# Moving all query, key and value projections of the next sequence out of the attention steps and into the tail beside the experts

**Profiler page.** The page is one execution under the profiler, slowest core; times in us unless marked ns, Lnnn a source line. Parts: engine busy times, 40 slices in busy tenths (PEclk is TensorE's granted clock), DMA queues, the critical chain, the costliest instruction groups (busy, mean ns, idle before and its releaser), DMA issues. The chain is left out here.

```text
span 4688.3 us, 92884 instructions
## 1 busy us (share of the span) xinstructions
PE 3858.5 (82%) x35913; PEld 2592.0 (55%) x35913; DVE 2542.9 (54%) x5727; ACT 2196.9 (47%) x4976; POOL 1248.8 (27%) x1743
## 2 busy tenths in 40 slices
PE   4888889788888878889788897888978788898876
PEld 2555556465555555555555564655656555555545
DVE  4555465555645555465555655556555564655544
ACT  2545355454544535455354554545545354554532
POOL 2232322313222132322323222132221322223210
PEclk9989889899898988989898898888989889998986
DMA  2000000000000000000000000000000000000000
GB/s 60 1 6 2 8 2 1 8 2 8 2 5 5 2 8 2 8 2 1 8 2 8 2 1 8 2 8 2 1 9 2 8 2 6 4 1 6 2 3 3
DMA packets 32352, 25.46 MB, mean 5 GB/s; under 512 B 4368, under 2 KB 30544, under 8 KB 31856
## 3 DMA queue, kind: packets, MB, share of 16 engines
q1 hardware_dynamic: 31856, 18.72, 1.4%
HBM read 14.52 MB, written 4.19 MB: 4 GB/s over the span
## 5 line engine op out<-in xcount | busy, mean ns | idle before, releaser
L538 ACT ACTIVATE ATT<-PS,NMX 128x512 f32<-128x512 f32 x1024 | 694.9, 683 | 764.9 <-DVE NMX L758 763.3
L758 DVE TENSOR_REDUCE NMX<-PS 128x1 f32<-128x512 f32 x1024 | 656.5, 683 | 418.7 <-PE PS L987 417.8
L987 PE MATMUL PS<-QKT 64*128 64x512 f32 x2048 | 660.4, 728 | 155.2 <-issue 113.8
L994 PEld LDWEIGHTS PS<-ID,ATT 128*128 128x128 f32 x4096 | 481.7, 150 | 436.4 <-issue 411.4
L1035 PE MATMUL PS<-ATT,VE 128*64 128x128 f32 x8192 | 613.0, 297 | 4.0 <-ACT ATT L559 4.0
L994 PE MATMUL PS<-ID,ATT 128*128 128x128 f32 x4096 | 609.7, 296 | 0.3
L1035 PEld LDWEIGHTS PS<-ATT,VE 128*64 128x64 f32 x8192 | 490.9, 149 | 79.0 <-issue 45.3
L622 ACT ACTIVATE WATT<-WATT 128x512 f32<-128x512 f32 x256 | 161.6, 631 | 665.2 <-DVE WATT L863 422.7
L481 POOL COPY RECB<-REC 128x512 f32<-128x512 f32 x128 | 78.6, 614 | 1418.7 <-DVE REC L763 1418.7
L559 ACT ACTIVATE ATT<-PS 128x512 f32<-128x512 f32 x800 | 444.7, 602 | 0.0
L779 DVE TENSOR_REDUCE SS<-SQ 128x5 f32<-128x320 f32 x256 | 124.5, 486 | 428.9 <-ACT VE L551 260.5
(11 more groups left out here) (194 smaller groups left out, 6436.1 us busy)
## 6 DMA issues: line engine op xcount, KB each, us to landing
X<-in_x SPq DMA_DIRECT2D x32, 256.0 KB, 2.8
out<-X1B SPq DMA_DIRECT2D x16, 256.0 KB, 2.2
WQKV<-in_wqkv SPq DMA_DIRECT2D x1, 768.0 KB, 4.7
WG<-in_wg_t SPq DMA_DIRECT2D x1, 576.0 KB, 5.4
WU<-in_wu_t SPq DMA_DIRECT2D x1, 576.0 KB, 6.4
WD<-in_wd_t SPq DMA_DIRECT2D x1, 576.0 KB, 7.7
WO<-in_wo_t SPq DMA_DIRECT2D x1, 512.0 KB, 5.3
W<-in_w SPq DMA_DIRECT2D x2, 256.0 KB, 4.0
```

Of the source, the lines that this page charges most:

```text
L538: act.activation(PR[:, u % NP, :], PS[:, plan.bank("scores", u), :], ACT.Exp, bias=NMX[:, u:u + 1], accum_out=SUM[:, u:u + 1]).then_inc(s. ...
L758: dv.tensor_reduce(NMX[:, u:u + 1], PS[:, plan.bank("scores", u), :], AX.X, ALU.max, negate=True).then_inc(s.neg_max, 1)
L987: pe.matmul(PS[:, banks[half], :], QKT[rows, g % 2, j % 2, t * P:(t + 1) * P], QKT[rows, g % 2, 2, :], start=True, stop=True).then_inc(s.s ...
L994: last = pe.transpose(PS[:, bank, k * P:(k + 1) * P], PR[:, v % NP, k * P:(k + 1) * P], ID[:, :])
```

**Timings so far.**

- time, median of 3 (lowest to highest): 4690.24 us (4687.67 to 4693.96)
- profiled execution: its own time, span: 4690.14 us, 4688.3 us
- PE busy (matmul): 3858.5 us, 82%
- DVE busy: 2542.9 us, 54%
- ACT busy: 2196.9 us, 47%
- GpSimd (POOL) busy: 1248.8 us, 27%
- mean granted TensorE clock: 0.899 of full
- one full pass of the loop: 288.2 us (first scores at 1695.3 and 1983.5 us)
- score maximum L758, mean of one: 683 ns, 1024 of them
- probability copy on ACT L559, mean of one: 602 ns, 800 of them
- sum of squares on DVE L779, mean of one: 486 ns, 256 of them
- rms power on POOL L456, mean of one: 1181 ns, 256 of them

**Computes.**

```
block 1, attention:  q = x Wq^T (16 heads of 64), k = x Wk^T, v = x Wv^T (4 groups of 64)
                     q, k = rms_norm then rotary turn;  scores = q k^T over all 512 keys
                     attn = softmax(scores);  y = (attn v) Wo^T          (no scale, no mask)
block 1, experts:    xn = layernorm(x); 16 experts of width 64, 4 of them per token by a
                     sigmoid router, and a shared one: silu(xn G^T) * (xn U^T) D^T
block 1, out:        x1 = x + silu(experts) * y
block 2:             windowed attention with 16 heads of 8 (windows of 64, blended), a GELU
                     network, and a gated network of width 352 in blockwise FP4
```

**Modification.** All 16 projection tiles of sequence b+1 are made in the tail of the pass of sequence b, one in each of 16 slots, the first nine beside the expert chunks; none is left in the attention steps. The buffers of keys, queries (QKT) and values (VE) hold four groups and not two. The normed, transposed sequence has a second copy (XNA), and the norm is made in step 27 and on. Of the rotary turn the last addition goes from POOL to DVE. The probability copies alternate between ACT and DVE (32 each in a pass; before 50 and 14). The tail has 20 slots, not 16. Within the slots some pieces change their order, and the down projection uses the bank of the context.

```diff
 def evac_on_act(u):
-    return u % 4 != 1 or u >= DVE_EVACS
+    return u % 2 == 0
...
-NORM = TAIL + 1
-MOE = {TAIL + 1 + c: c for c in range(NCH + 1)}
-NEXT = TAIL + 1 + NCH + 1
-PROJ = {GS_ * (g - 1) + at: NT * g + t for g in range(1, KV) for t, at in enumerate((1, 2, 3, 4))}
-PROJ_NEXT = {NEXT + t: NT * KV + t for t in range(NT)}
-DOWN = {NEXT: (0, 1), NEXT + 1: (2, 3)}
-OUTP = {NEXT + 2: (0, 1), NEXT + 3: (2, 3)}
-LOGIT = NEXT + 3
+NORM, XTURN = 27, 30
+FIRST = TAIL + 1
+MOE = {FIRST + c: c for c in range(NCH + 1)}
+PROJ = {FIRST + p: p for p in range(KV * NT)}
+TURN = {n + 2: p for n, p in PROJ.items()}
+DOWN = {FIRST + 11: (0, 1), FIRST + 12: (2, 3)}
+ROUTED = FIRST + 13
+LOGIT = FIRST + 16
+OUTP = {FIRST + 17: (0, 1), FIRST + 18: (2, 3)}
...
-SLOTS_A = NEXT + NT + 3
+SLOTS_A = FIRST + KV * NT + 4
...
-        QKT = sb("QKT", [P, 2, REP // 2 + 1, S])
-        VE = sb("VE", [P, 2, NT, DH])
...
+        QKT = sb("QKT", [P, KV, REP // 2 + 1, S])
+        VE = sb("VE", [P, KV, NT, DH])
...
GpSimd, one tile:
-                                pool.wait_ge(s.rope_parts, plan.tiles(p))
-                                qk = T1[:, i, 0:GH, :]
-                                ch.link(pool.tensor_tensor(qk, qk, T2[:, i, :, :], ALU.add))
-                                pool.wait_ge(s.rstd_qk, plan.tiles(p))
-                                ch.link(pool.tensor_tensor(T1[:, i, GH:GH + 1, :], qk[:, REP:GH, :],
+                                pool.wait_ge(s.rope_parts, p + 1)
+                                qk = T1[:, p % 3, 0:GH, :]
+                                pool.wait_ge(s.rstd_qk, p + 1)
+                                ch.link(pool.tensor_tensor(T1[:, p % 3, GH:GH + 1, :], qk[:, REP:GH, :],
                                                            wide(RS[:, i, REP:GH], DH), ALU.mult))
...
VectorE, one tile:
+                                ch.put(dv.tensor_tensor(T1[:, p % 3, 0:GH, :], ps.rearrange("p (h d) -> p h d", d=DH),
+                                                 COS[:, t, :, :], ALU.mult))
+                                ch.link(dv.tensor_tensor(T2.rearrange("p h (c d) -> p h c d", c=2),
                                                  ps.rearrange("p (h c d) -> p h c d", c=2, d=DH // 2)[:, :, ::-1, :],
+                                                 SIN[:, t, :, :].rearrange("p h (c d) -> p h c d", c=2), ALU.mult))
+                                dv.tensor_tensor(T1[:, p % 3, 0:GH, :], T1[:, p % 3, 0:GH, :], T2, ALU.add)\
                                     .then_inc(s.rope_parts, 1)
...
TensorE, behind the value products and ahead of the expert chunk of the slot:
+                            if n in plan.proj:
+                                p = plan.proj[n]
+                                g, t = p // NT, p % NT
+                                if p == 0:
+                                    pe.wait_ge(s.xt_ready, 1)
+                                bank = take("proj", p)
+                                pe.matmul(PS[:, bank, 0:GW], XNA[:, t * P:(t + 1) * P], WQKV[:, g, :],
+                                          start=True, stop=True).then_inc(s.proj_psum, 1)
```

More of the change, by code:

```diff
@@ L104, in __init__ @@
         self.main, self.ahead = main, ahead
-        self.proj = {**(PROJ if main else {}), **(PROJ_NEXT if ahead else {})}
-        self.turn = {n + (2 if p < NT * KV else 3): p for n, p in self.proj.items()}
-        self.before = NT if main else NT * KV
+        self.proj = PROJ if ahead else {}
+        self.turn = TURN if ahead else {}
         self.uses = uses = []
         for n in range(SLOTS_A):
+            if main and n in SUMS:
+                uses.append(("sums", SUMS[n]))
+            if ahead and n == XTURN:
+                uses.append(("xn", 0))
             if main and n < STEPS:
@@ L126, in __init__ @@
                     uses.append(("expand", MOE[n]))
[L127 to L130, removed]
+            if n in self.turn:
+                uses.append(("turned", self.turn[n]))
             if ahead and n == LOGIT:
                 uses.append(("logits", 0))
+            if main and n == min(OUTP):
+                uses.append(("attn", 0))
     def bank(self, kind, i):
         return BR[self.uses.index((kind, i)) % len(BR)]
[L137 to L144, removed]
 LEAD = 12
@@ L151 @@
 XQ_AT = (1, 3, 4, 9, 11, 12)
-DVE_EVACS = 56
 FH_PARTS = 2
@@ L527, in layer0 @@
                         for n in range(SLOTS_A):
-                            if plan.ahead and n == NEXT:
+                            if plan.main and n in SUMS:
+                                k = SUMS[n]
+                                act.wait_ge(s.sums_psum, k + 1)
+                                act.activation(CXT[:, k, :], PS[:, plan.bank("sums", k), :], ACT.Copy)\
+                                    .then_inc(s.sums_copied, 1)
+                            if plan.ahead and n == XTURN:
                                 act.wait_ge(s.xt_psum, 1)
-                                if plan.main:
-                                    act.wait_ge(s.up_psum, NCH + 1)
-                                act.activation(XNT[:, :], PS[:, plan.bank("xn", 0), :], ACT.Copy).then_inc(s.xt_ready, 1)
+                                act.activation(XNA[:, :], PS[:, plan.bank("xn", 0), :], ACT.Copy).then_inc(s.xt_ready, 1)
+                                if not plan.main:
+                                    act.activation(XNT[:, :], PS[:, plan.bank("xn", 0), :], ACT.Copy)
                             i = n if plan.main else -LAG_O - 1
@@ L560, in layer0 @@
                                         .then_inc(s.pt_by_act, 1)
[L561 to L565, removed]
-                            yield MID
[L567 to L575, removed]
+                            yield MID
+                            if n in plan.proj:
+                                p = plan.proj[n]
+                                i = p % 2
+                                bank = plan.bank("proj", p)
+                                act.wait_ge(s.proj_psum, p + 1)
+                                if p >= 2:
+                                    act.wait_ge(s.sumsq, p - 1)
+                                act.activation(SQ[:, i, :, :],
+                                               PS[:, bank, 0:GH * DH].rearrange("p (h d) -> p h d", d=DH), ACT.Square)
+                                g = p // NT
+                                if plan.main:
+                                    act.wait_ge(s.pv_psum, GU // 2 * (g + 1))
+                                act.activation(VE[:, g, p % NT, 0:DH], PS[:, bank, GH * DH:GW], ACT.Copy)\
+                                    .then_inc(s.v_ready, 1)
                             if plan.main and n == TAIL:
@@ L592, in layer0 @@
                                         .then_inc(s.weights_copied, 1)
-                            if plan.main and n == NEXT + 2:
+                            if n in plan.turn:
+                                p = plan.turn[n]
+                                g, t = p // NT, p % NT
+                                act.wait_ge(s.turned_psum, p + 1)
+                                if plan.main:
+                                    act.wait_ge(s.s_psum, GU * (g + 1))
+                                act.activation(QKT[:, g, :, t * P:(t + 1) * P],
+                                               PS[:, plan.bank("turned", p), 0:3 * P].rearrange("p (h s) -> p h s", h=3),
+                                               ACT.Copy).then_inc(s.turned_copied, 1)
+                            if plan.main and n == ROUTED:
                                 act.wait_ge(s.moe_psum, 1)
-                                act.activation(GSIL[:, :, :], PS[:, plan.bank("routed", 0), :]
+                                act.activation(GSIL[:, :, :], PS[:, BO, :]
                                                .rearrange("p (t h) -> p t h", t=NT), ACT.Silu).then_inc(s.moe_silu, 1)
@@ L943, in freed @@
                         elif kind == "proj":
-                            pe.wait_ge(s.rope_parts, plan.tiles(i))
+                            pe.wait_ge(s.rope_parts, i + 1)
                         elif kind == "gate":
@@ L955, in freed @@
                         elif kind == "turned":
-                            pe.wait_ge(s.turned_copied, plan.tiles(i))
+                            pe.wait_ge(s.turned_copied, i + 1)
                         elif kind == "weights":
@@ L978, in layer0 @@
                         for n in range(SLOTS_A):
+                            if plan.main and n in SUMS:
+                                j = SUMS[n]
+                                pe.wait_ge(s.sums_spread, j + 1)
+                                bank = take("sums", j)
+                                for t in range(NT):
+                                    last = pe.transpose(PS[:, bank, t * P:(t + 1) * P], RECB[:, t * P:(t + 1) * P], ID[:, :])
+                                last.then_inc(s.sums_psum, 1)
```

(76 more changed lines are left out.)

78 lines of the change are left out of this document (33 added, 45 removed).

**Predicted.** The prediction took the attention steps to be bound by the round through four banks. 20 us saved in each of 14 full passes, with the edge passes, gave 4690 - 280 - 38 - 9 + 36 = 4403, stated as 4415 us, range 4280 to 4570.

**Outcome.** The kernel now needs 8.3% less time.

The changed kernel took 4304.47 us (median of four runs, 4299.16 to 4306.93); the kernel before, on the same chip, 4692.1 us. The ratio is 0.9172, with a 95% interval from 0.9156 to 0.9188: 388 us or 8.3% less.

The account below looks back on a forecast made before the run.

Parts of the forecast that it names:

- What bounds the steps: Attention steps: no engine is full; scores, maximum, exponential, transposition and copy through four banks bound them; a tile adds two users.
- 43 us a pass from the step rates: Attention steps: about 10 steps of a pass at 5.6 us instead of 9.9 save 43 us.
- The discount to 38 us: Attention steps: 38 us taken instead of 43, for block 2's start and 18 more DVE copies of 0.68 us.
- block 2's start: First attention steps: block 2's start also slows them, one ground for taking 38 us instead of 43.
- The tail, 18 us more a pass: Tail: twelve more tiles make it 68 us, 20 more; perhaps 2 come back, so 18 is set against the steps' 38.
- won back from block 2's end: End of a pass: the 9 us in which block 2 alone ended it give perhaps 2 us back.
- The passes at the edges: Opening pass, making 16 tiles and not 4, loses about 36 us; first attention pass saves 9, last some 38.
- The other side: Steps and tail: block 2 and clock cause slow steps, 15 us saved, tail 28 us longer; about 4890 us; slower: 0.07.
- The clock's share: Attention steps: the clock drops with the gaps that a projection tile's delay makes; no size given.

**Why the prediction was right, and which sizes were off.**

**The main cause.** The kernel became 388 us faster because twelve projection tiles a pass left the attention steps. With the tiles left out of the kernel before and nothing else changed, the steps of a full pass (one that runs block 2 as well; there are 14) took 166.0 us instead of 211.7, and the kernel 3980.8 us instead of 4686.6. The largest part of those 45.7 us came of TensorE waiting, and not of the tiles' work: a tile took the next bank of a ring of four, which held the scores of the same step, so TensorE stood until their exponential was done, and held up the value product and block 2 behind it. The tiles' matmuls alone cost 6.3 us a pass when they took no turn in the ring; with their turns in the ring, in the old place, 38.5; what ScalarE, VectorE and GpSimd did for the tiles added 7.2.

**What bounds the steps: right.** The prediction named the round through the four banks, and said that a tile puts two more users into it and its chain into ScalarE's and VectorE's order. Both are there, and they overlap. The turns in the ring cost 32.2 us a pass where TensorE's matmuls were the tiles' only work, and the three other engines' work then added 7.2. With the tile's matmuls moved behind the value product, where the turns cost only 7.8, the three engines' work cost 19.3 (steps of 199.4 us with it and 180.1 without). So moving the whole tile within the step gave only 12.3 us, and taking out the other engines' work only 7.2, of the 45.7 that both together cost. In the first attention pass, where block 2 doesn't run, the tiles cost 28.8 us: banks of their own took away 13.1 of them.

**43 us a pass from the step rates: the product right, partly by luck.** The prediction compared steps of about 9.9 us with steps of 5.6 us in one pass and multiplied the difference of 4.3 by ten steps. Leaving the tiles out gave 45.7, but otherwise made up. In the mean of the 14 full passes the twelve steps with a projection took 8.3 us, and 5.6 without the tiles: 2.7 less in each, 32.4 together. Another 13.3 came from the steps behind them, in most of which a tile is turned (transposed). Nor does block 2 put the same work into each step, as the prediction had it: with the tiles left out, the steps still took from 3.5 to 8.5 us, while most steps of the first attention pass, without block 2, took 3.4.

**The discount to 38 us: wrong size.** The steps saved 43.6 us in a full pass. The discount stood for block 2's start and for 18 more probability copies on VectorE. Three measured terms make up the saving: the tiles -45.7, the sums ahead of the scores -4.9 (with them put back behind the scores the changed kernel took 4371.7 us in place of 4304.5), and the even split of the copies between ScalarE and VectorE +5.1 (with the old split it took 4231.9 us). Added they are -45.5; the 1.9 that this misses by is not attributed. The prediction named no gain from the sums' order at all. Of the discount's two grounds, the cost of the split is there, and the sums' gain, which it left out, makes up for it; for block 2's start no run shows a cost to the saving.

**The tail, 18 us more a pass: right.** It was 18.1, 73.2 to 91.3 us. From its first matmul for tiles or experts to the last turn of a tile the tail of one pass took 68.7 us, for which the prediction had 68; the same stretch before took 48.1. There the ring shows again. In the kernel after, PE's timeline beside the expert chunks:

```profile
1783.51 0.52 PE L1049 MATMUL PS<-ID,ATT 128*128 128x128 f32 x3 [0.43 <-DVE ATT L783]
...
1787.35 0.52 PE L1049 MATMUL PS<-ID,ATT 128*128 128x128 f32 x3 [0.53 <-DVE ATT L783]
...
1791.47 0.52 PE L1049 MATMUL PS<-ID,ATT 128*128 128x128 f32 x3 [0.82 <-DVE ATT L783]
```

These are slots of 3.8 and 4.1 us, and each turn of a tile waits for the rotary addition of a later tile, whose bank it takes. The even fit of 18 is partly luck: two microseconds were booked as won back from block 2's end, and in fact the order of the ends turned around. Before, block 2 ended 11.6 us behind block 1; now VectorE's timeline has block 2's last operation at 1842.99 us and block 1's last 6 us later:

```profile
1842.99 0.69 DVE L920 TENSOR_TENSOR X1B<-X1B,XLP 128x512 f32<-128x512 f32 x1
...
1849.17 0.69 DVE L806 TENSOR_TENSOR X<-X,GSIL 128x512 f32<-128x512 f32 x1
```

**The passes at the edges: direction right.** The opening lost 31.2 us (forecast 36), the first attention pass won 7.1 (forecast 9), the last one won 42.0 in its steps (forecast 38). From its last step to the end it won another 7.3 us, which the prediction did not have and no run was made for.

**The sum.** 4415 us was forecast and 4304 measured, near the lower end of 4280 to 4570. The prediction added its terms up to 4403; they give 4399 (4690 - 280 - 38 - 9 + 36). Of the 110 us of miss, 78 are the 5.6 us a pass in the discount, 14 times; 16 are the rounding up from 4399; 11 the last pass and its end, 5 the opening, and the first attention pass took 2 back. The remaining 2 are the difference between medians and the two profiled executions. The other side, with steps held by block 2 and the clock and a tail of 28 us more, needed a saving of 15 us in the steps, and those came to 43.6.

**The clock's share.** The prediction said that the clock drops with the gaps, and put no size on it. With the tiles' matmuls in the ring, and none of the other engines' work for them, the granted clock over the steps of the 14 full passes was 0.93 in the mean, without their turns 0.98, for the same matmuls; before and after the change it was 0.91 and 0.96. In the ring the clock was at its lower level (0.5) from 1449.0 to 1452.4 us, behind a wait of 2.03 us that ended at 1448.1; sixteen matmuls of the value product took 1.95 us there, and 1.07 a step later at 1.0. This is TensorE's timeline of that kernel, with the window that shows the clock (the 0.50) below it:

```profile
1448.12 0.91 PE L1025 MATMUL PS<-WQKV,XNT 128*128 128x384 f32 x2 [2.03 <-ACT ATT L539]
...
1450.60 1.95 PE L1042 MATMUL PS<-ATT,VE 128*64 128x128 f32 x16
...
1458.63 1.07 PE L1042 MATMUL PS<-ATT,VE 128*64 128x128 f32 x16
```

```profile
1449.00:1452.40 3.40, 3.40 (x37) 2.82 (x35) 0.00 (x0) 1.31 (x3) 0.00 (x0) 0.50 0.02 5
```

So a wait costs more than its length. The 32.2 us of the turns divide, in the mean of the 14 full passes, into 15.8 us in which TensorE was idle and 16.3 in which it was busy longer with the same matmuls. It was busy at the lower level for 30.0 us of a pass's steps in the ring and 5.7 without. At the rates above, twice the time for the same matmuls, these 24 us cost some 12 more than at the upper level (an estimate); about 4 of the busy time are not attributed. In the same way TensorE was busy at the lower level for 38.2 us of the steps of the kernel before, 8.8 with the tiles left out and 13.2 after the change, so by the same estimate some 12 of the 43.6 us that the steps won came by way of the clock. It isn't the whole: the first attention pass had a clock of 0.99 before and after, and its steps fell from 140.8 to 109.6 us. No run held the clock and changed the waits alone in a full pass.

**What to carry to other kernels.**

When banks are handed out round a ring in program order, count the turns that one step takes. If an extra user makes the ring lap within a step, it waits for a result of that same step, and everything behind it on the in-order engine waits too: a turn that cost 32.2 us a pass ahead of the independent work cost 7.8 behind it, and its matmuls alone 6.3. Compare steps with and without the extra user in the trace of the kernel before, over all passes and step by step: here one pass gave 43 us where 45.7 were measured, with a gain per step that was too large and a count of steps that was too small. Parts that overlap can't be priced by removing one of them: the other engines' work for the tiles cost 7.2 us a pass beside the wait and 19.3 without it. And test each small companion of a large change by itself: here one (the even split of the copies) lost some 70 us inside a gain of 388, and another (the sums' order) made about as much.

**What the runs showed of the hardware.**

- TensorE's matmul work was nearly free where it filled a step that waited for other engines: twelve projections and twelve turns, about 1.0 us together (0.65 and 0.35 from start to next start in the tail's timeline), 12 in all when the engine is full, added 6.3 us to a full pass.
- Moving a copy of 128x512 from ScalarE (595 ns) to VectorE (684 ns) cost more than the 89 ns between them: 18 copies a pass moved, and the steps grew by 5.1 us. VectorE also makes the maxima for which ScalarE waits in every step; that this is the reason is likely and not shown by a run.
- VectorE and GpSimd get in each other's way in the new tail. VectorE's rotary addition (two inputs in SBUF) takes 0.49 us by itself and took 0.81 when it began 0.46 us before the end of a product on GpSimd. It doesn't run slower, it is held: all 77 additions that began beside such a product, 0.24 to 0.80 us before its end, ended 0.35 us behind it. The 104 that began beside the power of the rms norm (128x5) took 0.49 to 0.51 us, so a small GpSimd instruction didn't hold them. That power went from 1181 to 1260 ns in the mean. The Trainium skill, "SBUF — State Buffer", section "Who interferes with whom", says that a VectorE instruction with two SBUF inputs contends with a GpSimd instruction that reads SBUF. These rows agree with it:

```profile
1789.70 1.27 POOL L480 TENSOR_TENSOR ATT<-WATT,R 128x512 f32<-128x512 f32 x1
...
1790.51 0.81 DVE L783 TENSOR_TENSOR ATT<-ATT 128x320 f32<-128x320 f32 x1
```
